# Pairwise-interaction tower: dividing the field pairs anew between TensorE, VectorE, ScalarE and GpSimd

## The diff under test

`PLAN` is written anew. By its tokens:

| slots of each kind | before | after |
|---|---|---|
| `t`, tile, multiplied by VectorE | 50 | 74 |
| `c`, tile, copied by ScalarE, multiplied by GpSimd | 38 | 34 |
| `s`, unit, multiplied by VectorE, summed by ScalarE | 44 | 43 |
| `v`, unit, multiplied and summed by VectorE | 68 | 49 |

Of the last 150 slots 63 are `v` and 12 `t` in the plan before, 45 and 41 in the plan after, whose first `s` come within the first 25 slots. The last eight slots are tiles after, four before. `v_prod` has three buffers for two. Tile sums fill four z tiles for three and unit sums three for four, seven in all as before; `STAGES` is computed from the plan, in parts of two, two, one and two z tiles as before. `w2_sb` has a place of its own and is loaded without a wait, and `lone` (the gather of couple 11) lies in `w1_sb`, so that the load of layer 1's weights waits for couple 11's transposes.

```diff
 PLAN = """
-g0 +8 +9 g1 +0 +10 g2 t8.9 +1 t8.10 t0.1 t0.0 t9.10 t8.8 g3 t8.0 t8.1 +2 t9.0 t0.2 t1.2 t8.2 t9.1 g11 t9.2 t10.0
-+3 t10.1 t0.3 t1.3 t2.3 t2.2 g4 t8.3 t9.3 +11 t10.2 t8.11 t9.11 t10.11 t10.10 g5 t10.3 t11.0 +4 t11.1 s4.0.0
-s4.0.1 s4.0.2 p v4.0.3 p t11.2 g6 p t11.3 p p t10.4 +5 r t11.4 p s5.0.0 p v5.0.1 p s5.0.2 p v5.0.3 p t4.5 g7 p p
...
-v19.1.0 p p s19.1.1 p p r v19.1.2 p p s19.1.3 p p r v16.3.0 p s16.3.1 p p p r v16.3.2 p r v16.3.3 p p r v17.3.0
-p r v17.3.1 p p p r v17.3.2 p p r v17.3.3 p p p c18.14 c18.15 m r c19.12 m r c19.13 m t19.14 t19.15 m
+g0 +8 +9 g1 +0 +10 g2 +1 t8.9 t0.1 t0.0 t8.10 g3 t9.10 t8.8 +2 t8.0 t0.2 t1.2 t8.1 t8.2 g4 t10.0 t10.1 +3 t10.2
+s9.0.0 s9.0.1 t0.3 p p t1.3 g5 p t2.3 p t2.2 +4 s9.0.2 p t8.3 p t10.3 p p t8.4 p s4.0.0 g11 p s4.0.1 p v4.0.2 p
+s4.0.3 +5 v9.0.3 p t4.5 p t4.4 p p t8.5 p s5.0.0 p s5.0.1 g6 p r v5.0.2 p s5.0.3 p +11 t8.11 p p t9.11 p t10.11
...
+r v17.1.0 p t16.18 p p s17.1.1 p
...
+r v17.3.2 m p c3.16 r v17.3.3 m p c3.17 r v18.3.0 m p c3.18 r s18.3.1 m p t3.19 p p v18.3.2 p s18.3.3 p r v19.3.0
+p s19.3.1 p r v19.3.2 p r v19.3.3 p p c19.4 p c19.5 m r t19.6 m p p t19.7 p p r t16.12 p p t16.13 p t16.14 p p
+t16.15
 """
-V_RING = 2
+V_RING = 3
-STAGES = (("z0", "u0"), ("z1", "u1"), ("u2",), ("u3", "z2"))
+def stages():
+    known = sorted([(z_at(k), f"z{k}") for k in range(Z_SUMMED)] + [(turn_at(h), f"u{h}") for h in range(Z_TURNED)])
+    names = [name for _, name in known]
+    last = f"z{Z_SUMMED - 1}"
+    names.remove(last)
+    names.append(last)
+    cuts = [0, 2, 4, Z_COUNT - 2, Z_COUNT]
+    return [tuple(names[a:b]) for a, b in zip(cuts, cuts[1:])]
+
+STAGES = stages()
-        lone = sb("lone", [P, BATCH_TILES, 2 * D])
+        w2_sb = sb("w2_sb", [P, H1_TILES, H2])
-        w2_sb = gathered[:, len(GATHERED_OCTETS) - 1, 0:2, :].rearrange("p t c -> p (t c)").rearrange(
-            "p (k n) -> p k n", n=H2)
+        lone = w1_sb[:, ONE_HOT_RING, :].rearrange("p (t c) -> p t c", t=BATCH_TILES)
...
             sp.wait_ge(one_hot_left, HOT_TILES * 2 * len(HOT_COUPLES))
+            for m in range(COUPLES):
+                if octet_of(m) == HOT_OCTET and m not in HOT_COUPLES:
+                    wait_bank_filled(sp, "couple", m)
             sp.dma_start(w1_sb[:], w1.rearrange("k p n -> p k n")).then_inc(mlp_loaded, 16)
...
-            wait_bank_filled(sp, "couple", COUPLES - 1)
-            sp.dma_start(w2_sb, w2.rearrange("(k p) n -> p k n", p=P)).then_inc(w2_loaded, 16)
+            sp.dma_start(w2_sb[:], w2.rearrange("(k p) n -> p k n", p=P)).then_inc(w2_loaded, 16)
```

More of the change, by code:

```diff
@@ L39 @@
 PLAN = """
-g0 +8 +9 g1 +0 +10 g2 t8.9 +1 t8.10 t0.1 t0.0 t9.10 t8.8 g3 t8.0 t8.1 +2 t9.0 t0.2 t1.2 t8.2 t9.1 g11 t9.2 t10.0
-+3 t10.1 t0.3 t1.3 t2.3 t2.2 g4 t8.3 t9.3 +11 t10.2 t8.11 t9.11 t10.11 t10.10 g5 t10.3 t11.0 +4 t11.1 s4.0.0
-s4.0.1 s4.0.2 p v4.0.3 p t11.2 g6 p t11.3 p p t10.4 +5 r t11.4 p s5.0.0 p v5.0.1 p s5.0.2 p v5.0.3 p t4.5 g7 p p
-t4.4 p t10.5 +6 t11.5 p s6.0.0 p r v6.0.1 p s6.0.2 p r v6.0.3 p t4.6 g12 p p t5.6 +7 t10.6 p s7.0.0 p r v7.0.1 p
-s7.0.2 p r v7.0.3 p p s8.1.0 g13 p p r v8.1.1 +12 r v8.1.2 p p s8.1.3 p p p c4.7 r v9.1.0 m p r v9.1.1 p p c5.7
@@ L45 @@
[L45 to L54, removed]
@@ L55 @@
-r v19.0.1 s19.0.2 m p r v19.0.3 p p p c19.10 c19.11 r v16.1.0 m p s16.1.1 p r v16.1.2 m p p c18.12 r v16.1.3
-s17.1.0 m p p p c18.13 r v17.1.1 s17.1.2 m p r v17.1.3 p s18.1.0 p p r v18.1.1 p r v18.1.2 p p s18.1.3 p p r
-v19.1.0 p p s19.1.1 p p r v19.1.2 p p s19.1.3 p p r v16.3.0 p s16.3.1 p p p r v16.3.2 p r v16.3.3 p p r v17.3.0
-p r v17.3.1 p p p r v17.3.2 p p r v17.3.3 p p p c18.14 c18.15 m r c19.12 m r c19.13 m t19.14 t19.15 m
+g0 +8 +9 g1 +0 +10 g2 +1 t8.9 t0.1 t0.0 t8.10 g3 t9.10 t8.8 +2 t8.0 t0.2 t1.2 t8.1 t8.2 g4 t10.0 t10.1 +3 t10.2
@@ new lines @@
+s9.0.0 s9.0.1 t0.3 p p t1.3 g5 p t2.3 p t2.2 +4 s9.0.2 p t8.3 p t10.3 p p t8.4 p s4.0.0 g11 p s4.0.1 p v4.0.2 p
+s4.0.3 +5 v9.0.3 p t4.5 p t4.4 p p t8.5 p s5.0.0 p s5.0.1 g6 p r v5.0.2 p s5.0.3 p +11 t8.11 p p t9.11 p t10.11
+p p t10.10 p r p c11.4 g7 r t11.5 p s11.0.0 +6 v11.0.1 p t4.6 p t5.6 p p t8.6 p t11.6 m p p s6.0.0 p s6.0.1
+v6.0.2 g12 +7 r v6.0.3 p t4.7 p t5.7 p p t6.7 p p c6.6 r t8.7 p s7.0.0 m p c11.7 r s7.0.1 p v7.0.2 m +12 v7.0.3
+p c12.4 g13 r t12.5 p t12.6 p p s11.0.2 p t12.7 p t9.12 p p s11.0.3 t11.12 m p p s9.1.0 p v9.1.1 p s9.1.2 g14
@@ new lines @@
++13 r v9.1.3 p t12.13 p t12.12 p p t13.4 p p c13.5 r s10.1.0 t13.6 p p t13.7 m p p c9.13 g15 +14 r v10.1.1 p
+s10.1.2 p t12.14 p s10.1.3 p t13.14 p p v12.0.0 t14.0 p p s12.0.1 p t14.1 m p p c14.2 g16 r v12.0.2 +15 r
+s12.0.3 p t12.15 p p v13.0.0 p s13.0.1 p t13.15 p t14.15 p p s13.0.2 m p t14.14 p r v13.0.3 +16 c14.3 g17 r
+v15.0.0 p s15.0.1 p t14.4 p p t14.5 p r s15.0.2 p v15.0.3 p t14.6 p p c14.7 m r v8.3.0 p s8.3.1 m +17 r v8.3.2 p
+c16.17 r v8.3.3 m p c16.16 r v10.3.0 m p c15.4 r v10.3.1 m p s10.3.2 p t15.5 g18 p p s10.3.3 p t15.6 p r v16.1.0
@@ new lines @@
+p t15.7 p p s16.1.1 p t9.14 p p c9.15 g19 r v16.1.2 p s16.1.3 p t11.13 +18 r v17.1.0 p t16.18 p p s17.1.1 p
+t17.18 p t11.14 m p p s17.1.2 p r v17.1.3 +19 c11.15 r v18.1.0 m p c16.19 r v18.1.1 m p s18.1.2 p t17.19 p p r
+v18.1.3 p c18.19 s8.4.0 m p r v8.4.1 p p c18.18 r v8.4.2 m p c0.16 s8.4.3 m p r v9.4.0 p c0.17 r v9.4.1 m p
+c0.18 r v9.4.2 m p c0.19 r v9.4.3 m p c1.16 r s10.4.0 m p v10.4.1 p c1.17 r v10.4.2 m p c1.18 r v10.4.3 m p
+c1.19 r s11.4.0 m p v11.4.1 p c2.16 r v11.4.2 m p c2.17 r v11.4.3 m p c2.18 r v17.3.0 m p s17.3.1 p c2.19 r
@@ L59 @@
+v17.3.2 m p c3.16 r v17.3.3 m p c3.17 r v18.3.0 m p c3.18 r s18.3.1 m p t3.19 p p v18.3.2 p s18.3.3 p r v19.3.0
+p s19.3.1 p r v19.3.2 p r v19.3.3 p p c19.4 p c19.5 m r t19.6 m p p t19.7 p p r t16.12 p p t16.13 p t16.14 p p
+t16.15
 """
```

## What the kernel has to compute

```python
e = jnp.stack([tbl_f[ids[:, f]] for f in range(40)], axis=1)    # (512, 40, 64), shortened
i_idx, j_idx = np.triu_indices(40, k=1)                         # 780 pairs
viW = jnp.einsum('bpd,pde->bpe', e[:, i_idx, :], W)             # W: (780, 64, 64)
z = jnp.einsum('bpe,bpe->bp', viW, e[:, j_idx, :])
h = jnp.concatenate([z, dense_ctx], axis=1)                     # (512, 796)
h = jnp.maximum(h @ W_top1 + b_top1, 0.0)                       # 512 wide
h = jnp.maximum(h @ W_top2 + b_top2, 0.0)                       # 256 wide
y = h @ W_top3                                                  # (512, 1)
```

## The kernel as it stood

| what | value |
|---|---|
| time, median of 3 runs | 363.9 us (363.63 to 367.21) |
| the profiled execution: its time, its span | 363.75 us, 361.8 us |
| TensorE (PE) busy | 318.8 us, 88% |
| VectorE (DVE) busy | 297.7 us, 82% |
| ScalarE (ACT) busy | 228.6 us, 63% |
| GpSimd (POOL) busy | 220.2 us, 61% |
| the chain that ended last | PE 82%, issue 9%, ACT 5%, DVE 2% |

### One profiled run, no edit

How to read it: one execution, slowest core, us unless ns; L and a number is a source line. 1 busy time by engine, 2 the same in 40 slices (tenths; PEclk the granted TensorE clock), 3 DMA queues, 4 the chain that set the end, 5 groups by cost and what they waited for, 6 DMA issues and landing times.

```text
span 361.8 us, 5339 instructions
## 1 busy us (share of the span) xinstructions
PE 318.8 (88%) x1408; PEld 111.7 (31%) x1408; DVE 297.7 (82%) x294; ACT 228.6 (63%) x1485; POOL 220.2 (61%) x181
## 2 busy tenths in 40 slices
PE   2999999999998788897999889899999896767997
PEld 1654322333322232232333323233333231212332
DVE  3986787779999999997779999997789999999530
ACT  1011000027977888996599999797589989993232
POOL 6777777777774379787448988883477630002700
PEclk9999999999999899999999999999999999996999
DMA  7691113483222122221212321220113000000000
GB/s 218 177 310 35 27 27 83 116 288 85 56 57 49 60 56 65 55 60 51 66 30 75 80 62 49 66 52 2 58 67 110 1 0 1 2 1 1 0 2 0
DMA packets 16299, 23.50 MB, mean 65 GB/s; under 512 B 4767, under 2 KB 5279, under 8 KB 16270
## 3 DMA queue, kind: packets, MB, share of 16 engines
q1 hardware_dynamic: 11918, 18.70, 16.7%
q0 software_dynamic: 4352, 4.47, 6.4%
HBM read 23.15 MB, written 0.00 MB: 64 GB/s over the span
## 4 chain that ended last, share of the span: by engine, by line
PE 82%; issue 9%; ACT 5%; DVE 2%; DMA 1%; SPq 0%; DVEq 0%; ACTq 0%
PE u_ps L705 29%; PE u_ps L709 22%; PE z_ps L727 12%; PE t_ps L650 5%; PE t_ps L644 4%; ACT s_prod L503 3%; PE t_ps L670 3%; PE z_ps L644 2%; PE u_ps L765 2%; PE u_ps L650 2%; DMA h_part<-in_tbl 1%; DVE unit_sums L598 1%; ACT c_prod L493 1%; PE u_ps L771 1%; PE t_ps L681 0%
## 5 line engine op out<-in xcount | busy, mean ns | idle before, releaser
L503 ACT ACTIVATE s_prod<-s_prod 128x64 f32<-128x64 f32 x704 | 168.8, 246 | 3.8 <-DVE s_prod L586 3.8
L451 POOL DMA_INDIRECT gathered<-in_tbl,ids_sb x128 | 122.4, 956 | 39.4 <-issue 37.2
L463 POOL TENSOR_TENSOR c_prod<-c_prod,emb 128x1024 f32<-128x1024 f32 x38 | 89.4, 2365 | 79.3 <-ACT c_prod L493 79.0
L705 PE MATMUL u_ps<-w_sb,emb 64*128 64x512 f32 x448 | 118.2, 628 | 22.0 <-issue 21.9
L503 ACT ACTIVATION_READ_ACCUMULATOR s_prod<-s_prod 128x1 f32 x704 | 135.4, 192 | 0.0
L709 PE MATMUL u_ps<-emb,w_sb 64*128 64x512 f32 x352 | 94.0, 628 | 7.6 <-issue 7.3
L591 DVE TENSOR_TENSOR v_prod<-u_ps,gathered 128x1024 f32<-128x1024 f32 x68 | 83.3, 1225 | 15.7 <-PE u_ps L705 7.3
L598 DVE TENSOR_REDUCE unit_sums<-v_prod 128x16 f32<-128x1024 f32 x68 | 82.1, 1209 | 0.0
L577 DVE TENSOR_TENSOR t_prod<-u_ps,emb 128x1024 f32<-128x1024 f32 x50 | 59.2, 1218 | 13.4 <-PE u_ps L709 13.4
L705 PEld LDWEIGHTS u_ps<-w_sb,emb 64*128 64x128 f32 x448 | 39.1, 187 | 92.6 <-issue 92.2
L586 DVE TENSOR_TENSOR s_prod<-u_ps,gathered 128x1024 f32<-128x1024 f32 x44 | 53.5, 1218 | 6.5 <-PE u_ps L705 5.6
(11 more groups left out here) (37 smaller groups left out, 81.3 us busy)
## 6 DMA issues: line engine op xcount, KB each, us to landing
w_sb<-in_w_entries SPq DMA_DIRECT2D x50, 256.0 KB, 2.7
gathered<-in_tbl,ids_sb POOLq DMA_INDIRECT x128, 2.5
w_sb<-in_w SPq DMA_DIRECT2D x1, 1792.0 KB
z_sb<-in_ids_t SPq DMA_DIRECT2D x6, 256.0 KB, 3.9
h_part<-in_tbl SPq DMA_DIRECT2D x6, 224.0 KB
gathered<-in_w SPq DMA_DIRECT2D x1, 512.0 KB, 4.2
h_part<-in_tbl SPq DMA_DIRECT2D x6, 26.0 KB
lone<-in_tbl,ids_sb POOLq DMA_INDIRECT x8, 2.4
```

Source lines behind the costliest of these rows:

```text
L451: nc.gpsimd.indirect_dma_start(out=gathered_tile(m, bt)[:, side * D:(side + 1) * D], out_offset=None, in_=tables[q], in_offset=bass.Indire ...
L463: nc.gpsimd.tensor_tensor(c_prod[:, k % C_RING, :, :], c_prod[:, k % C_RING, :, :], by, ALU.mult).then_inc(c_ready, 1)
L503: last = nc.scalar.activation(one, one, ACT.Copy, accum_out=unit_sums[:, bt, first + f:first + f + 1])
L705: nc.tensor.matmul(out, emb[rows, a, x * P:(x + 1) * P], w_sb[rows, ring, :], start=True, stop=True).then_inc(u_ready, 1)
```

## Forecast, written ahead of the run

The prediction took TensorE to bind alone after the change: 240 / 0.977 = 246 us for the 260 us from 80 to 340 us, 14 us less. Sum: 363.9 - 15 = about 349 us, 8 in 10 between 339 and 360.

## On the chip

The kernel now needs 9.0% less time.

The changed kernel takes 332.6 us (331.91 to 333.31) beside 365.55 us for the kernel before: a ratio of 0.910, with an interval of 0.9035 to 0.9165, faster by 9%.

What follows compares the result with a forecast made beforehand.

Steps and rivals of the forecast that it cites:

- Two engines take turns: Between 80 and 340 us, TensorE is busy 227.2 and VectorE 235.4 of 260 us; three ring slots cannot level unit runs.
- TensorE then binds alone: From 80 us on, after the change, TensorE sets the pace, as full as from 240 to 280 us (39.08 of 40).
- TensorE's 227 busy us become 240: In the 260 us from 80 us on, 24 more tile slots add 12.8 us of TensorE selector sums.
- the added sums: TensorE's selector sums for 24 more tile slots among the last 150 slots: 0.53 us each, 12.8 us.
- the stretch lasts 246 us: The part from 80 to 340 us was to take 240 / 0.977 = 246 us for 260, 14 us less.
- VectorE saves 16 us: In the last 150 slots, 18 fewer `v`, 29 more `t`, six fewer `s`: VectorE goes from 235 to about 219 us.
- The rival: TensorE's 33 idle us from 80 to 340 us stay, added sums come on top: about 374 us; slower given 0.11.
- Start, tail and the later load of layer 1's weights: Start and the tail after the last slot stay as they are; later loading of layer 1's weights has time to hide.

## Looking back

### Why the prediction had the side right and the size wrong

The main cause of the 33 us is the order of the slots: at the shifted load it mixes tile and unit slots finely enough that TensorE hardly ever waits for a place in `u_ps`. Its stops ahead of the slots' matmuls fell from 29.6 to 3.6 us. Neither the load alone (362.6 us for 364.1) nor the buffer alone (353.0 for 364.4) nor both in the old order do this. With the changed kernel's slots only put into a coarser order (units before tiles in blocks of eight) the time was 354.6 us instead of 332.6, and in the old order with nearly the same load and the third buffer 356.0 us. From slot 26 to the last these three kernels keep VectorE busy for 222 us each, and take 261.1, 261.5 and, in the new order, 239.5 us. With two buffers it is the same: 336.0 us in the new order, 362.6 in the old one with nearly the same load.

Point by point:

- *Two engines take turns, neither is full, and a ring of three slots cannot level out the runs of `v` slots (multiplied and summed by VectorE).* Right, and the most useful step: it said what there was to win. Before the change every stop of TensorE ahead of a slot ended 0.10 us behind VectorE's multiply of a `v` slot three places ahead. From 80 us to the last slot, TensorE's idle time went from 32.8 to 4.0 us.
- *TensorE then binds alone and is 97.7% busy.* Right: 225.15 of 229.1 us, 98.3%, with VectorE at 92%. The share was assumed from the fullest 40 us of the kernel before, for a finer mixture; with the changed kernel's slots in blocks of eight it was 92.7%, so it does hang on the mixture.
- *TensorE's 227 busy us become 240 with the added sums, so the stretch lasts 246 us.* This is the step that failed: the 227 us were too large a term. The added sums were sized right (0.53 us for each tile slot, 10.7 us for 20 more slots in all), but not all of the 227 us was work. With the sums in it, TensorE was busy for only 225 us in the stretch after the change, 15 less than forecast. The slots' own matmuls show it: they kept TensorE busy for 175.0 us for 168 slots before, 161.8 us for 166 slots after, 1.04 and 0.97 us a slot. That is 13 of the 15 us; two of the 13 are the two slots that the new order had behind it by 80 us. A slot whose four matmuls start after a stop is a record of 1.13 us, while in an unbroken run of slots the next one follows after 0.86 or 0.96 us, with the records overlapping. And in two places the clock was low: TensorE was busy for 9.0 us there at half its speed, so that 4 to 5 us of the 227 are an effect of the clock (an estimate, half of these 9.0 us). The Trainium skill warns of this reading (Perfetto Trace Analysis, Identifying the Most-Contended Engine): the busy time of matmuls is a poor measure of how near TensorE is to its limit, and the busy time of weight loads is one to use instead. The trace agrees with the warning, since matmuls' busy time fell while work was added. It does not show that weight loads tell more: from the old stretch to the new one their share rose from 30% to 34%, that of matmuls from 87% to 98%, by nearly the same factor.
- *VectorE saves 16 us.* The durations gave 16; its busy time in the stretch fell by 24 (235.4 to 211.3 us), since the stretch from 80 us begins ahead of the last 150 slots that were counted: 21 multiplies and 19 reduces of `v` slots fewer lie in it, for 18, and neighbouring records overlap more. And 58 gaps behind reduces, which are not busy time, went as well, 0.22 us each from start to start, 13 us in all. The prediction named the third buffer without a price. Alone in the old kernel it was worth 11 us (353.0 for 364.4), alone undone in the new one 3.3 us (335.96 for 332.6) of 30 x 0.22 = 6.6: where TensorE's stops wait for VectorE nearly all of a gap counts, where TensorE holds the pace half of it. The Trainium skill (VectorE: DVE Perf Modes, The DRAIN you can't avoid) reports that eight VectorE copies took the same time with a semaphore behind each as with one behind the last, so that a semaphore cost nothing extra there. For the multiplies and reduces here the trace differs, and decides: a multiply that waits for the reduce just ahead starts 0.13 us after its end, one that does not starts 0.08 or 0.09 us before it.
- *The rival: stops that are not cured, with the added sums on top, 374 us.* The rival's mechanism is real, its price too high: the load moved in the old order left the kernel at 362.6 us. Stops fell there only from 29.6 to 19.5 us, and between slots 160 and 180 the added sums and layer 1's matmuls kept TensorE full; this cancelled the saving, but did not exceed it.
- *Start, tail and the later load of layer 1's weights.* As forecast, they matter little: by 80 us the changed kernel is two slots further on, and the tail is 21.4 us for 21.8. (The plan before ends in six tile slots, not in the four named above.)

What stays open: whether the new order would help at the old loads (the run with the new order and the old loads took 375.0 us, but had a stop of 11.75 us of its own), and so what the shifted load is worth in the new order. Where the order's worth comes from is known in part: in the coarser order 11.6 us of the stops waited for VectorE to leave a place in the ring, 4.4 us for ScalarE's copies, which stand behind its sums.

### What to carry to other kernels

Where a producer feeds two kinds of consumers through a short ring, equal sums of work are not enough: the same work, with units before tiles in blocks of eight slots, took 354.6 us for the 332.6 of the finer mixture. Take a floor for TensorE from back-to-back starts in its fullest stretch, not from its busy share in a stretch with stops. And count buffers by the wait for the instruction just ahead, too: a buffer that the count of live products does not ask for took 11 us off a kernel whose stops waited for VectorE.

### What the runs showed of the hardware that was not expected

Short stops were followed by the lower clock. Timeline of TensorE in the kernel before, about 330 us, and a window of it (its last three columns are the granted clock, the DMA share and GB/s):

```profile
326.30 1.13 PE L705 MATMUL u_ps<-w_sb,emb 64*128 64x512 f32 x4 [1.25 <-issue]
328.78 2.08 PE L709 MATMUL u_ps<-emb,w_sb 64*128 64x512 f32 x4 [1.35 <-issue]
331.27 2.08 PE L709 MATMUL u_ps<-emb,w_sb 64*128 64x512 f32 x4 [0.41 <-issue]
```

```profile
330.00:335.00 5.00, 4.59 (x9) 1.03 (x6) 4.12 (x4) 2.03 (x2) 2.87 (x2) 0.51 0.00 0
```

TensorE had stood still for 1.25 and 1.35 us between slots; then the four matmuls of a slot took 2.08 us for 1.13, at a granted clock of 0.51, the lower of its two levels (1.2 of 2.4 GHz), while the record shows it nearly always busy. The kernel before shows this about 125 us too, behind stops of 1.36 and 1.35 us; the changed kernel nowhere (its clock is 1.00 in every window). Not every such stop is followed by it: behind those of 1.36, 1.35 and 1.36 us at 302 to 309 us the slots took 1.13 us. In the coarser order it followed a stop of 2.45 us:

```profile
154.83 2.05 PE L717 MATMUL u_ps<-w_sb,emb 64*128 64x512 f32 x4 [2.45 <-issue]
```

The load moved in the old order had a mean clock of 0.972 to 0.976 in its four runs, the kernel before beside it 0.976 to 0.991 in seven.
